# Attention blocks of a fused transformer kernel: the score maximum goes first and the other work last on VectorE, the exponential goes first on ScalarE

## The diff under test

On ACT each step's exponential now stands ahead of the previous step's high part, the high part of the output moves from the second to the third step of four, and the copy of the spread sums from the third to the fourth. On DVE the masked minimum and the bias stand ahead of all else in a step; the scaling of the output moves from the start of the first step of four to the end of the second, its low part from the start of the third to the end of the fourth, and the reciprocals from the start of the second to the end of the third. After the last group the last reciprocal comes ahead of the scaling. Nothing is added or left out, and TensorE, POOL and the DMA queue keep their programs.

```diff
@@ ACT @@
             def attend(g, u):
                 k = 8 * g + u
+                act.wait_ge(lifted, k + 1)
+                nc.scalar.activation(xn[:, (u + 2) % 4, :], xn[:, (u + 2) % 4, :], ACT.Exp, bias=lift[:, u % 4:u % 4 + 1],
+                                     scale=-1.0, accum_out=psum_p[:, u:u + 1]).then_inc(exped, 1)
                 if u:
                     p_hi_part(g, u - 1)
                 elif not (isinstance(g, int) and g == 0):
                     p_hi_part(g - 1, 7)
-                act.wait_ge(lifted, k + 1)
-                nc.scalar.activation(xn[:, (u + 2) % 4, :], xn[:, (u + 2) % 4, :], ACT.Exp, bias=lift[:, u % 4:u % 4 + 1],
-                                     scale=-1.0, accum_out=psum_p[:, u:u + 1]).then_inc(exped, 1)
-                if u % 4 == 1 and not (isinstance(g, int) and g < 2):
+                if u % 4 == 2 and not (isinstance(g, int) and g < 2):
                     o_hi_part(g - 2, u // 4)
-                if u == 2 and not (isinstance(g, int) and g < 2):
+                if u == 3 and not (isinstance(g, int) and g < 2):
                     spread_copy(g - 2, 1)
-                if u == 6 and not (isinstance(g, int) and g == 0):
+                if u == 7 and not (isinstance(g, int) and g == 0):
                     spread_copy(g - 1, 0)
@@ DVE @@
             def attend(g, u):
                 k = 8 * g + u
                 first = isinstance(g, int) and g == 0
-                if u % 4 == 0 and not (isinstance(g, int) and g < 2):
-                    o_scale(g - 2, u // 4)
-                if u % 4 == 2 and not (isinstance(g, int) and g < 2):
-                    o_lo_part(g - 2, u // 4)
-                if u == 5:
-                    invert(g, 0)
-                if u == 1 and not first:
-                    invert(g - 1, 1)
                 dve.wait_ge(scored, k + 1)
...
                 nc.vector.tensor_reduce(lift[:, u % 4:u % 4 + 1], nmax[:, u % 4, :], AX.X, ALU.add).then_inc(lifted, 1)
+                if u == 6:
+                    invert(g, 0)
+                if u == 2 and not first:
+                    invert(g - 1, 1)
+                if g >= 2:
+                    if u % 4 == 1:
+                        o_scale(g - 2, u // 4)
+                    if u % 4 == 3:
+                        o_lo_part(g - 2, u // 4)
 
             for g in range(G):
                 for u in range(8):
                     attend(g, u)
-            o_scale(G - 2, 0)
             invert(G - 1, 1)
-            o_lo_part(G - 2, 0)
-            o_scale(G - 2, 1)
-            o_lo_part(G - 2, 1)
-            o_scale(G - 1, 0)
-            o_lo_part(G - 1, 0)
-            o_scale(G - 1, 1)
-            o_lo_part(G - 1, 1)
+            for g in (G - 2, G - 1):
+                for pair in range(2):
+                    o_scale(g, pair)
+                    o_lo_part(g, pair)
             o_cut(1, 1)
```

## The program it belongs to

```python
q = rmsnorm((x @ q_proj_w.T).reshape(B, Q, 32, 128).transpose(0, 2, 1, 3), q_norm_w)
k = rmsnorm(...)   # 8 heads, each repeated for 4 query heads
v = ...            # the same
scores = jnp.einsum('bhqd,bhkd->bhqk', q, k) * scale + attention_mask
attn = jax.nn.softmax(scores.astype(jnp.float32), axis=-1).astype(q.dtype)
out = jnp.einsum('bhqk,bhkd->bhqd', attn, v)
return out.transpose(0, 2, 1, 3).reshape(B, Q, NUM_HEADS * HEAD_DIM) @ o_proj_w.T
```

## Where the time went without the edit

| | before |
|---|---|
| median of 3 runs | 686.34 us |
| the profiled execution's own time | 687.63 us |
| span of its trace | 685.6 us |
| TensorE matmul busy | 602.7 us (88%) |
| DVE busy | 443.5 us (65%) |
| ACT busy | 425.7 us (62%) |
| TensorE busy from 400 to 460 us | 47.28 of 60 us |
| ACT busy in the same stretch | 50.16 of 60 us |
| DVE busy in the same stretch | 38.15 of 60 us |
| share of the DMA engines in the same stretch | 0.75 |
| one exponential (L740) and the read of its sum | 712 and 188 ns, 128 times |
| one high part of it (L726) | 625 ns, 128 times |
| one masked minimum (L1166) and its bias (L1169) | 687 and 155 ns, 128 times |
| one low part of the output (L1139) | 692 ns, 32 times |
| one scaling of the output (L1134) | 700 ns, 32 times |

### Its profile

One profiled execution on the slowest core, in us unless ns is written; L12 is line 12 of the kernel. 1 busy time (PEld: TensorE's weight loads), 2 busy tenths in 40 slices (PEclk: granted clock), 3 DMA queues, 4 the chain that ended last, 5 costly groups with the idle time before them and its releaser, 6 DMA issues.

```text
span 685.6 us, 11317 instructions
## 1 busy us (share of the span) xinstructions
PE 602.7 (88%) x2897; PEld 279.8 (41%) x2898; DVE 443.5 (65%) x1051; ACT 425.7 (62%) x1147; POOL 261.3 (38%) x203
## 2 busy tenths in 40 slices
PE   4979999999997999987887787787787999995997
PEld 1435544444443444433433333333333444443443
DVE  4896986567668778775665665665665555377323
ACT  4757335644564778789888888888888444342201
POOL 0380014444401455568666666666666000003000
PEclk9999999999999999999999999999999999997899
DMA  7911104344210698869777877777777754610001
GB/s 231 417 63 61 63 0 154 116 158 186 107 61 18 153 226 188 200 127 187 147 139 144 147 138 142 149 139 139 150 139 139 281 207 166 240 63 0 1 1 62
DMA packets 179601, 93.40 MB, mean 136 GB/s; under 512 B 170344, under 2 KB 170472, under 8 KB 175728
## 3 DMA queue, kind: packets, MB, share of 16 engines
q1 hardware_dynamic: 179568, 93.02, 53.2%
HBM read 50.00 MB, written 1.05 MB: 74 GB/s over the span
## 4 chain that ended last, share of the span: by engine, by line
PE 52%; ACT 19%; issue 13%; DVE 13%; DMA 1%; ACTq 1%; SPq 0%; DVEq 0%
PE bank L1311 47%; ACT arena L740 12%; DVE arena L1166 3%; ACT arena L715 2%; ACT arena L726 2%; PE bank L1624 1%; DMA arena<-in_stream 1%; PE bank L1658 1%; DVE arena L849 1%; DVE lift L1169 1%; DVE arena L829 1%; DVE ln_st L823 1%; DVE arena L973 1%; PE bank L1321 1%; DVE arena L893 1%
## 5 line engine op out<-in xcount | busy, mean ns | idle before, releaser
L1311 PE MATMUL bank<-arena 128*128 128x512 f16 (+1 forms) x2448 | 553.1, 383 | 68.3 <-DVE arena L1139 44.5
L1311 PEld LDWEIGHTS bank<-arena 128*128 128x128 f16 (+1 forms) x2448 | 236.5, 98 | 363.2 <-issue 77.3
L483 POOL TENSOR_TENSOR arena<-arena 128x512 f16<-128x512 f32 x128 | 148.3, 1159 | 81.3 <-ACT arena L726 81.3
L740 ACT ACTIVATE arena<-arena,lift 128x512 f32<-128x512 f32 x128 | 91.1, 712 | 29.7 <-DVE lift L1169 29.7
L819 DVE SCALAR_TENSOR_TENSOR arena<-arena 128x512 f16<-128x512 f32 (+1 forms) x104 | 72.3, 750 | 34.7 <-ACT arena L507 34.7
L1166 DVE CUSTOM_DVE_ANT_0 arena<-bank,arena 128x512 f32<-128x512 f32 x128 | 87.9, 687 | 2.1 <-POOL arena L483 1.7
L726 ACT ACTIVATE arena<-arena 128x512 f16<-128x512 f32 x128 | 80.0, 625 | 4.5
L507 ACT ACTIVATE arena<-arena 128x512 f16<-128x512 f32 (+1 forms) x104 | 57.7, 618 | 39.8 <-PE bank L1311 34.6
L473 POOL TENSOR_TENSOR arena<-arena 128x512 f16<-128x512 f32 x32 | 45.1, 1408 | 66.4 <-DVE arena L1085 66.4
L1139 DVE SCALAR_TENSOR_TENSOR arena<-bank,arena 128x512 f16<-128x512 f32 x32 | 22.1, 692 | 58.6 <-ACT arena L715 58.6
L453 POOL TENSOR_TENSOR arena<-arena 128x1024 f32<-128x1024 f32 x11 | 26.0, 2359 | 49.0 <-ACT arena L609 49.0
(11 more groups left out here) (150 smaller groups left out, 516.2 us busy)
## 6 DMA issues: line engine op xcount, KB each, us to landing
arena<-in_stream SPq DMA_DIRECT2D x28, 1024.0 KB, 4.9
arena<-in_ffn_scale SPq DMA_DIRECT2D x11, 768.0 KB, 5.2
arena<-in_ffn_int SPq DMA_DIRECT2D x11, 512.0 KB, 3.3
arena<-arena SPq DMA_TRANSPOSE x160, 3.3
arena<-in_stream SPq DMA_DIRECT2D x8, 256.0 KB, 6.0
arena<-in_nat SPq DMA_DIRECT2D x2, 1024.0 KB, 10.2
arena<-in_x SPq DMA_DIRECT2D x1, 1024.0 KB, 7.7
out<-arena SPq DMA_DIRECT2D x4, 256.0 KB, 2.2
```

The lines of the kernel that those rows point to most:

```text
L483: nc.gpsimd.tensor_tensor(p_nat[u][:, S2:2 * S2], xn[:, (u + 2) % 4, :], p_nat[u][:, 0:S2], ALU.subtract).then_inc(p_lo, 1)
L740: nc.scalar.activation(xn[:, (u + 2) % 4, :], xn[:, (u + 2) % 4, :], ACT.Exp, bias=lift[:, u % 4:u % 4 + 1], scale=-1.0, accum_out=psum_p[ ...
L1311: mm = nc.tensor.matmul(out_ap, w, m, start=start and n == 0, stop=stop and n == 3 * len(pairs) - 1, skip_group_check=True)
```

## On the chip

New time over old: 0.9648, so faster.

The changed kernel takes 662.28 us (median of 4 runs, 661.69 to 662.98) against 686.04 us of the kernel before in the same comparison; the ratio is 0.9648, with a 95% interval from 0.9623 to 0.9673. That is 24 us less, where 15 us were forecast. The measured time stands at the lower end of the forecast's range, 662 us.

What follows compares the result with a forecast made beforehand. The prediction took a longer ring through TensorE, DVE and ACT, 6.7 to 6.9 us per half group, as the bound: 0.5 to 0.7 us less in each of 28, 14 to 20 us, perhaps 1 us lost at the end; 671 us, from 662 to 681.

Steps and rivals of the forecast that it cites:

- The ring through DVE and ACT: In the attention, DVE stands in the output's low part before making ACT's next bias; ACT's 1.03 us idle per half group goes.
- ACT's gain from the exponential first: The sum's 188 ns read leaves ACT's path three times in four; ACT's half-group work falls from 6.35 to about 5.9 us.
- the longer ring that was left: From low part through 12 matmuls, third step's bias and exponential, two high parts, to low part: 6.7 to 6.9 us.
- The end of the attention: After the last group, scaling stands behind a reciprocal waiting for the last exponential; this may lose 1 us.
- The way to slower: Later high and low parts hold TensorE's bank, DVE stands in them: half group 7.5 us, 690 us; slower had chance 0.05.
- The transposes: In each half group of the attention they need 0.75 of 7.38 us, about 5.5 us.

## Afterwards

### Why the prediction was wrong in its size, with the direction and the mechanism right

**The main cause.** The change makes the kernel 24 us faster because DVE no longer waits for ACT ahead of the work that ACT waits for. Before, DVE stood about 2 us in each half group (four steps) in the low part of the output, until ACT had made its high part, and made the next minimum and bias only behind it, so that ACT in its turn idled 1.03 us. With that low part moved behind the third step's bias, and nothing else changed, the kernel takes 654.79 us against 686.80 us, a half group 6.22 us against 7.37 us. That is already more than the whole change gives (662.28 us against 686.04 us). The Trainium skill (PSUM — Partial Sum Buffer, Engine vs sequencer instructions) says that the queues of ScalarE, VectorE and GpSimdE are strict FIFO; the traces agree, as the bias that was ready to be made waited 2 us behind the low part.

**The ring through DVE and ACT, which was to be cut: right.** The prediction said that ACT's wait of 1.03 us goes. In the changed kernel ACT's waits for the bias fall from 27.9 to 11.9 us; what is left stands nearly always before the second step's exponential, whose bias must wait for TensorE's score. With DVE's new order alone no such wait is shown from 325 to 500 us, and ACT is busy 58.7 of 60 us.

**ACT's gain from the exponential first: wrong in size, and wrong as a gain.** The prediction took 0.45 us per half group off ACT's work, since the 188 ns read of the sum would fall out of its path three times in four. The trace of the kernel before shows only two such places in four steps: behind the second step's exponential stands the output's high part, behind the third's the spread copy. And the read stays on ACT; what shrinks is the distance from the start of an exponential to that of a high part right behind it, 0.83 to 0.92 us where the high part reads this exponential and 0.70 to 0.73 us where it reads the one before. In the kernel with the exponential first alone ACT's work per half group fell from 7.37 - 1.03 = 6.34 to 6.08 us, by 0.26 us. The time rose, to 704.70 us, as ACT then runs out of work behind the output's high part and waits 1.55 us there and 0.40 us behind the spread copy. On top of DVE's new order, ACT's new order costs 662.28 - 655.05 = 7 us.

**The length of the longer ring that was left: the step that failed.** The prediction summed 12 matmuls, the third step's minimum and bias, its exponential, the earlier high part, the output's high part and low part, and 0.5 us of handovers (from the end of one instruction to the start of the one that waits for it) to 6.7 to 6.9 us. The ring is the right one, and its operations without handovers, by the prediction's own terms, are 2.76 + 0.9 + 0.72 + 0.55 + 0.6 + 0.69 = 6.22 us. The trace shows 2.93 + 0.91 + 0.73 + 0.52 + 0.60 + 0.84 = 6.53 us from start to start in one half group and 6.60 us as the mean. So the handovers are 0.3 to 0.4 us, not 0.5 to 0.7, and nearly all of that lies at TensorE's two ends: 0.17 us from its matmuls to the minimum, and 0.15 or 0.27 us from the low part to its next matmul. The handovers between DVE and ACT and within ACT add nothing to the terms. So the change saved 0.78 us in each half group, where 0.5 to 0.7 was forecast, and 20.9 us over 27 of them, against 14 to 20 us. That this ring binds was shown by taking the 0.52 us of the earlier high part out of it: with the output's high part ahead of the earlier high part the kernel takes 652.63 us, and a half group 6.23 us, as by its trace another ring of 6.2 us, of TensorE and DVE alone, then binds.

**What else the size lacked.** The sum led to 666 to 673 us (14 to 20 us less, 1 us lost at the end), and nothing in it reaches 662 us; that the measured time stands just inside the range is luck. Against the sum's middle, 16 us, the spans of the two traces differ by 9 us more. About 4 us of these are the ring's, 3 us the end of the attention's, as told next, and 2 us lie at the start of the attention and behind it (0.5 and 1.3 us), where the prediction put nothing; what shortened those stays open.

**The end of the attention: wrong in sign.** One microsecond was to be lost there, since the scaling now stands behind a reciprocal that waits for the last exponential. This stretch became 2.1 us shorter. Before, TensorE made the 12 matmuls at its start in 4.44 us, behind a wait of 2.05 us; after, in 2.75 us, behind one of 1.39 us. TensorE's granted clock was 0.91 from 520 to 540 us in the kernel before, which is the first stretch here, and 1.00 from 500 to 520 us in the kernel after, the second:

```profile
520.00:540.00 20.00, 17.45 (x78) 8.02 (x77) 11.69 (x27) 13.81 (x30) 6.95 (x6) 0.91 0.79 214
```

```profile
500.00:520.00 20.00, 18.50 (x91) 8.62 (x90) 12.94 (x26) 12.86 (x27) 4.84 (x5) 1.00 0.83 222
```

Those 4.44 - 2.75 = 1.7 us are most of it; the rest is a wait of 0.35 us for the next low part that is not there any more. That the shorter wait kept the clock up was not tried by itself.

**The way to slower** (the later low part holds TensorE's bank, a half group of 7.5 us) did not come: TensorE's waits for the bank fell from 42.2 to 24.3 us. ACT's new order does lengthen the way to the low part, though: it costs 7 us against DVE's new order alone, and they come back when the output's high part stands right behind the exponential (652.63 us).

**The transposes** were put at 5.5 us of each half group and didn't bind: with DVE's new order alone, at 6.23 us a half group, the DMA engines' share was 0.90 to 0.93, and no wait for a transpose is among the waits shown. How much shorter a half group the transposes would allow was not tried.

### What to carry to other kernels

Where engines run fixed programs and none is full, look for an instruction that waits at the head of a queue with work behind it that another engine needs: put that work first, and let the wait come last. Walk the ring that is left by the starts of its instructions, and ask of each one on it whether it has to stand ahead of the next; here two exchanges, one of 32 us and one of 10 us, came from that, while a shorter program on the busiest queue, with its work pushed behind a later wait, made the kernel 18 us slower. Test a wait that the profile blames on an engine by halving that engine's work, before optimizing it.

### What the runs showed that was not expected

- The chain of waits went through POOL for a quarter of the span in the changed kernel, and DVE's minimum was said to wait for POOL 13.4 us. With POOL's work halved the time stayed (662.16 against 662.28 us), and the chain went through the ring in its place. The minimum waits for two engines, and POOL's signal came close to TensorE's.
- DVE can wait 32.2 us in the low part at no cost, and in the kernel before, where the same wait (56.5 us) stood ahead of the bias, moving it behind the bias gave 32 us.
- Three orders, with the moved low part alone, with all of DVE's part, and with the output's high part first, end at the same 6.22 to 6.23 us a half group, and not for the same reason. With the moved low part alone ACT never stops, and its own program takes 6.15 and 6.30 us in turn. With the output's high part first ACT has some slack (from a high part to the next exponential 0.65 us in the median, where 0.52 us is the least), and the ring of TensorE and DVE through the fourth step's score takes 6.16 us. With all of DVE's part both are there at once. A further gain would have to shorten both; none was tried.
